# A small vision tower on eight cores: attention scores by strips of 32 rows, the embedding by pairs of tiles, and a new order of the steps

## The chip, the cores and the metric

One Trainium2 chip, all 8 of its cores. Each core computes 8 of the 64 images with all the weights; there is no exchange between cores. The metric is the device time of one execution, in microseconds, of the slowest core.

## What is computed

A transformer of two blocks on 64 images of 96x96 pixels, cut into 16x16 patches: 36 patches and a class token, 37 rows of width 192. All in float32, cut here to what matters:

```
h = patches @ W + b + positions                       (768 -> 192)
h = h + attention0(layernorm(h))                      12 heads of 64, causal softmax, biases
h = h + bitlinear_ffn(layernorm(h))                   integers of 8 bits by -1, 0, 1; hidden 512, silu gate
h = h + attention1(layernorm(h))                      12 heads of 16, rotated q and k,
                                                      weights = (erf(q.k / 4) + 1) under the causal mask,
                                                      divided by their sum
x = layernorm(h)*g + b;  x = x' + attention2(x)       12 heads of 16, softmax, no causal mask
out = h + x + moe(layernorm(x))                       8 experts, 192 -> 768 -> 192, gelu, the best 2 of 8
```

"The last two attentions" are attention1 and attention2, with heads of 16.

## The kernel before, in words

**Tiles.** Two images make a tile of R = 74 rows, four tiles (i = 0 to 3) make a core's N = 296 rows, and two tiles a half (148 columns). The accumulators are one PSUM tensor `ps` of 8 banks: tile i owns banks 2i and 2i+1, half h banks 4h to 4h+3.

**Order.** Each engine runs its steps in the order of a text written out by hand, `ORDER` (lines 53 to 91): a token `name.12` calls the step `name` for tile (or half) 1 and then 2. Engines meet only at semaphores. On TensorE the order also holds `keep_NAME_i.n`: `keep` (L727 to L731) waits until bank space is free and runs n 128x128 products of ones that nobody reads. There are 73 of those in the order before and 103 in the new one. Every product in float32 shows as two records of the profile (a weight load and a matmul twice), so 73 fillers are the x146 of L731.

**Head of the kernel.** SyncE's queue issues the loads in program order: the image `xp` in three parts (L330), the first attention's weights `w1`, the masks, the weights `win` and `wout` of the bitlinear layers (L338, L339), and more. ScalarE's queue issues the embedding's weights `wtok` in three parts (L823). TensorE embeds all four tiles from each part as it comes (L468 to L473), VectorE adds positions and bias (L1084; `posb` at L1054 waits for the bias on GpSimd's queue), GpSimd computes 1/sqrt (L384, L386), `turn1` transposes (L485), ScalarE copies to `xf` (L827), and `qk0` (L495, L496) projects queries and keys of a half. `val0` (values of a tile, L499, L500) waits for the copied rows of tile 3. ScalarE's `magnitude` (L837) sums |win| and |wout| and waits for both; behind it in ScalarE's order stand `rready` (L982), which waits for the router's tables, and `exp0.0`, which the transposes `turn0.0` (L558) wait for.

**The bitlinear stage.** VectorE normalises (`rows`), finds the largest values and the scales (`scale1`, `scale2`, L1187 to L1194), rounds (`int1`, `int2`), gates (`gated`, L1221; `root2`, L1228). `residual0` writes `rq` (L1165) for GpSimd's 1/sqrt.

**Attention1.** `proj1` (half) projects k, swapped k, q and v with 32 columns a head: q in 16, its swapped partner in the other 16, so that 4 heads fill 128 rows. VectorE multiplies k by the cosines (L1256), and q by a table that is zero outside the head's own 32 rows, so that `Qz1` holds each head's query in 128 rows, 96 of them zero (L1264, three operations of 592 columns a half). `scores1` (tile) is 4 products a tile over all 128 rows (L675). Then `erf1` (ScalarE, L963), `weigh1` (VectorE, L1276), `weight1` (L638), `norm1` (L1283 to L1289), `oturn1` (L646), `oproj1` (L653), `res1`, `x1`, `y5`.

**Attention2.** `proj2` (half), then ScalarE spreads q in the same way with four operations a half (L970), `scores2` (tile) puts a mask into two banks (L696) and adds 12 products over 128 rows (L699), `softmax2` takes the maxima (L1115) and subtracts them (L1121), `exp2` (L861), `turn2` (L558), `turn2_out` (L866), `weight2` (L638), `norm2`, `oturn2`, `oproj2`, `res2`, `y6` (L1073, L1077), `turn6`, `low6`, `logits` (L714), `resid` (L724).

**Experts.** After the order, `up` (L770) and `down` (L779 to L786) of 8 experts run on TensorE; this part isn't touched.

## Time and profile before

| | us |
|---|---|
| median of 3 runs of the kernel before | 248.68 (248.55 to 251.02) |
| the profiled execution, its own time | 250.44 |
| its span, on core 2, the slowest | 248.6 |
| spans of cores 0 to 7 | 246.9, 243.0, 248.6, 244.5, 243.3, 242.3, 240.3, 245.3 |
| mean granted TensorE clock, core 2 and core 6 | 0.958 and 0.970 of full speed |

The span runs from a core's first to its last instruction; 1.8 us of the profiled execution lie outside it. All rows of the next section but one group are of core 2.

### The profile page before, as it was taken

Reading aid. Unit: us, or ns where it says so; the run is one execution under the profiler, and the core shown is the slowest. Engines: PE = TensorE matmul, PEld = TensorE weight load, DVE = VectorE, ACT = ScalarE, POOL = GpSimd, SP = SyncE. Lnnn points to the kernel's source line nnn. Section 1 sums busy time; section 2 is a strip of 40 time slices with the busy share of each in tenths; the row PEclk is TensorE's granted clock in tenths of the full one; section 3 lists DMA queues with packets and bytes.
Section 4 is the critical chain, followed back from the end, with each engine's and each line's share of the span. In section 5 each row is a group of like instructions: output and inputs, shape, how many; then the busy total and the mean of one; then the engine's idle time right before and its main releaser. Section 6 shows DMA issues by size and latency. Waiting matters only on the chain.

```text
span 248.6 us, 4880 instructions; the slowest of 8 cores (240.3 to 248.6 us)
## 1 busy us (share of the span) xinstructions
PE 231.2 (93%) x1868; PEld 208.6 (84%) x1868; DVE 160.5 (65%) x371; ACT 125.2 (50%) x271; POOL 99.1 (40%) x133
## 2 busy tenths in 40 slices
...
GB/s 141 203 248 298 148 280 262 272 0 4 204 23 0 3 0 4 0 40 185 0 3 0 0 3 3 0 127 99 0 0 73 151 221 157 67 5 0 0 0 39
DMA packets 6703, 20.28 MB, mean 82 GB/s; under 512 B 1335, under 2 KB 3143, under 8 KB 6360
## 3 DMA queue, kind: packets, MB, share of 16 engines
...
q0 software_dynamic: 384, 0.84, 2.4%
q10 hardware_dynamic: 432, 0.59, 0.9%
...
HBM read 19.74 MB, written 0.23 MB: 80 GB/s over the span
## 4 chain that ended last, share of the span: by engine, by line
PE 64%; DVE 13%; DMA 7%; SPq 6%; POOL 4%; issue 3%; ACT 2%; DVEq 0%; POOLq 0%; ACTq 0%
PE ps L770 14%; DMA select_in<-in_select_dram 7%; PE ps L495 5%; PE ps L496 5%; PE ps L779 3%; PE ps L638 3%; PE ps L570 3%; PE ps L558 3%; PE ps L780 3%; PE ps L786 3%; PE ps L784 3%; PE ps L785 3%; PE ps L731 2%; PE ps L499 2%; PE ps L500 2%
## 5 line engine op out<-in xcount | busy, mean ns | idle before, releaser
L432 POOL TENSOR_TENSOR e1l<-est,e1h 128x768 fp32r<-128x768 f32 x16 | 30.4, 1914 | 61.1 <-ACT e1h L940 61.1
L1387 DVE TENSOR_TENSOR gl<-graw,gh 128x296 fp32r<-128x296 f32 x48 | 39.3, 819 | 6.6 <-ACT gh L1029 5.8
L770 PE MATMUL ps<-xT,e1h 128*128 128x296 f32 x144 | 36.6, 318 | 0.0
L770 PE MATMUL ps<-xT,e1l 128*128 128x296 f32 x96 | 29.0, 313 | 0.0
L1029 ACT CAST gh<-graw 128x296 fp32r<-128x296 f32 x48 | 21.0, 438 | 13.0 <-PE ps L786 9.0
L770 PEld LDWEIGHTS ps<-xT,e1h 128*128 128x128 f32 x144 | 26.6, 203 | 0.2 <-issue 0.2
L495 PE MATMUL ps<-xf,w 128*128 128x148 f32 x108 | 24.4, 310 | 0.7 <-ACT xf L827 0.7
L1380 DVE TENSOR_TENSOR graw<-graw,ps 128x296 f32<-128x296 f32 x48 | 21.6, 453 | 3.6 <-PE ps L797 3.6
L1023 ACT ACTIVATE graw<-ps 128x296 f32<-128x296 f32 x48 | 19.9, 414 | 7.6 <-PE ps L770 7.6
L496 PE MATMUL ps<-xf,w 128*128 128x148 f32 x108 | 23.5, 301 | 0.0
L731 PE MATMUL ps<-ones 128*128 128x128 f32 x146 | 20.9, 286 | 0.0
L770 PEld LDWEIGHTS ps<-xT,e1l 128*128 128x128 f32 x96 | 19.5, 203 | 0.0
L495 PEld LDWEIGHTS ps<-xf,w 128*128 128x128 f32 x108 | 18.4, 205 | 1.2 <-ACT xf L827 1.0
L731 PEld LDWEIGHTS ps<-ones 128*128 128x128 f32 x146 | 18.5, 196 | 0.3
L496 PEld LDWEIGHTS ps<-xf,w 128*128 128x128 f32 x108 | 18.2, 202 | 0.0
L438 POOL TENSOR_TENSOR e<-est,e 128x384 fp32r<-128x384 f32 x16 | 17.4, 1090 | 0.0
L940 ACT CAST e1h<-est 128x768 fp32r<-128x768 f32 x16 | 13.2, 832 | 6.1 <-DVE wq_out L1143 3.5
L384 POOL TENSOR_TENSOR vare<-mv,eps_ln 74x1 f32<-74x1 f32 x20 | 5.3, 265 | 26.6 <-DVE mv L1061 26.4
L779 PE MATMUL ps<-gh,e 128*128 128x296 f32 x48 | 15.3, 319 | 0.0
L861 ACT ACTIVATE prob<-prob 74x444 f32<-74x444 f32 x16 | 8.7, 570 | 12.0 <-DVE prob L1121 12.0
L1115 DVE TENSOR_REDUCE peak<-ps 74x12 f32<-74x888 f32 x8 | 8.6, 1071 | 9.4 <-PE ps L543 7.2
L638 PEld LDWEIGHTS ps<-V,Pt 74*74 74x74 f32 x192 | 13.7, 147 | 0.9 <-DVE Pt L1276 0.7
...
## 6 DMA issues: line engine op xcount, KB each, us to landing
...
win_in<-in_win_dram SPq DMA_DIRECT2D x1, 1024.0 KB, 10.2
...
```

What stands on the lines that cost most here:

```text
L432: nc.gpsimd.tensor_tensor(e1l[:, c, :], raw, e1h[:, c, :].bitcast(F32), ALU.subtract).then_inc(W["el"], 1)
L438: nc.gpsimd.tensor_tensor(e2[:, k, D + K1:2 * D], raw[:, :, 0:K0], e2[:, k, 0:K0].bitcast(F32), ALU.subtract).then_inc(W["el"], 1)
L495: nc.tensor.matmul(ps[:, bank, a:a + HALF], w[:, 0, c:c + 128], xf[:, 0, at], start=True, stop=False)
L496: return nc.tensor.matmul(ps[:, bank, a:a + HALF], w[:, 1, c:c + 128], xf[:, 1, at], start=False, stop=True)
L638: mm = nc.tensor.matmul(ps[0:R, 2 * i, n * (HE + 1):(n + 1) * (HE + 1)], Pt1[:, i, n * R:(n + 1) * R], V1[:, i, n, :], start=True, stop=True)
L731: nc.tensor.matmul(ps[:, bank, 0:128], ones[:, :], ones[:, :], start=True, stop=True)
L770: mm = nc.tensor.matmul(ps[:, 2 + j % 4, 0:N], wt, xT[:, k, :], start=(n == 0), stop=(n == 4))
L779: nc.tensor.matmul(ps[:, 1, 0:N], w2[:, k, K0:D + K1], high, start=False, stop=False)
L1023: nc.scalar.activation(graw[:, j % RING, :], ps[:, 2 + j % 4, 0:N], ACT.Gelu).then_inc(X["gelu"], 1)
L1029: nc.scalar.copy(gh[:, j % 3, :], graw[:, j % RING, :]).then_inc(X["gh"], 1)
L1380: nc.vector.tensor_tensor(graw[:, j % RING, :], graw[:, j % RING, :], ps[:, 6 + j // FM % 2, 0:N], ALU.mult).then_inc(X["gate"], 1)
L1387: nc.vector.tensor_tensor(gl[:, j % 3, :], graw[:, j % RING, :], gh[:, j % 3, :].bitcast(F32), ALU.subtract).then_inc(X["gl"], 1)
```

## The change

1. Scores of attention1 and attention2 go by strips of 32 rows: a head's q and k stand in the same 32 rows, so each product takes its own 32 rows of `KT1` and `QT1` (12 products of 74 columns a tile), and the four strips of a half write to four banks. Both tiles of a half are done in one step (`strip1`, `strip2`), so `erf1`, `softmax2`, `weight1` and `turn2` wait for both tiles. `Qz1` becomes `QT1`: one VectorE operation a half in attention1, one ScalarE copy in attention2. A half's masks in attention2 are four products, as before.
2. The image is loaded by pairs of tiles: two parts for tiles 0 and 1 with `wtok` in two parts, one part for tiles 2 and 3 behind half of the keys' and queries' weights. `embed.1` is a step of TensorE's order, `sum1` and `y1` of VectorE's, `rstd1` of GpSimd's.
3. `rq` and `dscale` move from VectorE to GpSimd (`root1`, `dsc1`, `dsc2`).
4. `V1` and what follows it lie at another address (over expert slot 3); the load `quarter` goes, `rope_q` is a quarter of its size.
5. All four orders are new.

```diff
 ORDER tensor
-qk0.0 turn1.23 scores0.0 val0.01 turn0.0 scores0.1 qk0.1 turn0.1 quant.0 keep_turn0_0.1 val0.23 scores0.2
-weight0.01 scores0.3 turn0.2 oturn0.0 weight0.2 oproj0.0 turn0.3 oturn0.12 weight0.3 oproj0.1 oturn0.3 rturn.0
-oproj0.2 up.0 oproj0.3 rturn.1 keep_oturn0_2.2 up.1 rturn.2 keep_oturn0_3.4 up.2 keep_oturn0_3.94 hturn.0
-keep_oturn0_3.2 down.0 keep_oturn0_3.4 hturn.1 keep_oturn0_3.2 down.1 rturn.3 keep_up_2.2 up.3 keep_up_2.7
-turn3.01 proj1.0 hturn.23 keep_up_2.3 down.23 scores1.01 turn3.23 keep_down_2.8 weight1.0 proj1.1 weight1.1
-oturn1.0 scores1.2 oproj1.0 oturn1.1 scores1.3 oproj1.1 weight1.2 keep_oturn1_0.5 weight1.3 oturn1.2
-keep_oturn1_0.2 oproj1.2 turn5.01 keep_oturn1_0.2 oturn1.3 proj2.0 oproj1.3 turn5.2 scores2.01 keep_oturn1_2.6
-turn5.3 turn2.0 proj2.1 turn2.1 weight2.0 scores2.2 weight2.1 scores2.3 turn2.2 oturn2.01 keep_weight2_0.4
-weight2.2 turn2.3 oproj2.01 weight2.3 oturn2.2 keep_oturn2_0.2 turn6.0 oproj2.2 oturn2.3 turn6.1 logits.0
-oproj2.3 resid.0 logits.1 keep_oturn2_2.3 resid.1 turn6.2 keep_oturn2_2.1 resid.2 turn6.3 logits.2 resid.3
-logits.3
+embed.1 qk0.0 turn1.2 scores0.0 turn1.3 scores0.1 val0.01 turn0.01 qk0.1 quant.0 weight0.01 val0.23 oturn0.0
+scores0.23 oturn0.1 oproj0.0 turn0.2 oproj0.1 turn0.3 weight0.23 rturn.0 oturn0.2 keep_oturn0_1.2 oturn0.3
+oproj0.23 up.0 rturn.1 keep_oproj0_1.3 up.1 keep_oturn0_2.4 rturn.2 keep_oturn0_3.91 up.2 rturn.3
+keep_oproj0_3.5 up.3 keep_up_0.2 hturn.0 keep_up_0.6 hturn.1 down.01 keep_up_2.98 turn3.01 keep_up_2.1 hturn.2
+proj1.0 down.2 hturn.3 strip1.0 down.3 keep_hturn_2.6 turn3.2 keep_down_2.5 weight1.0 turn3.3 weight1.1 proj1.1
+oturn1.01 keep_weight1_0.2 oproj1.01 strip1.1 keep_oturn1_0.8 weight1.23 keep_oturn1_0.2 oturn1.2
+keep_oturn1_0.2 oturn1.3 oproj1.2 turn5.0 oproj1.3 turn5.1 keep_oturn1_0.2 proj2.0 turn5.2 keep_oturn1_1.2
+strip2.0 turn5.3 keep_oturn1_2.2 proj2.1 turn2.0 strip2.1 weight2.0 turn2.1 keep_turn2_0.5 turn2.2 weight2.1
+oturn2.0 keep_turn2_1.4 turn2.3 oproj2.0 oturn2.1 weight2.23 oturn2.2 oproj2.12 keep_oturn2_0.4 oturn2.3
+keep_oturn2_0.2 oproj2.3 turn6.0 keep_oturn2_0.1 turn6.1 keep_oturn2_0.6 turn6.2 logits.0 turn6.3 logits.1
+resid.012 logits.23 resid.3
 ORDER vector
-y5.2 res1.3 x1.3 softmax2.0 y5.3 softmax2.1 norm2.0 softmax2.2 norm2.1 softmax2.3 norm2.2
-res2.01 y6.01 norm2.3 low6.0 res2.2 low6.1 res2.3 y6.23 low6.23
+y5.2 x1.3 y5.3 softmax2.0123 norm2.012 res2.01 norm2.3 res2.2 y6.01 res2.3 low6.0 y6.23 low6.123
 ORDER scalar
-qk0_out.0 turn1_out.23 magnitude.0 rready.0 exp0.0 turn0_out.0 exp0.1 qk0_out.1
+qk0_out.0 turn1_out.2 magnitude.0 turn1_out.3 exp0.0 rready.0 exp0.1 turn0_out.01 qk0_out.1
...
+        def strips(i):
+            return ps[0:R, 4 * (i // 2):4 * (i // 2) + 4, i % 2 * 3 * R:(i % 2 + 1) * 3 * R]
...
-            for c in range(3):
-                sp.dma_start(xp[:, 2 * c:2 * c + 2, :], t["x"][:, 2 * c:2 * c + 2, :]).then_inc(IN[f"x{c}"], 16)
+            for c in range(2):
+                sp.dma_start(xp[:, 0, 3 * c:3 * c + 3, :], t["x"][:, 0, 3 * c:3 * c + 3, :]).then_inc(IN[f"x{c}"], 16)
...
                 if c == 1:
+                    sp.dma_start(xp[:, 1, :, :], t["x"][:, 1, :, :]).then_inc(IN["x2"], 16)
                     sp.dma_start(mask_in[:, :], t["masks"]).then_inc(IN["masks"], 16)
...
+            def embed(half):
+                for c in range(2):
+                    if half == 0:
+                        pe.wait_ge(IN[f"x{c}"], 32)
+                    elif c == 0:
+                        pe.wait_ge(IN["x2"], 16)
+                    for i in range(2):
+                        for k in range(3 * c, 3 * c + 3):
+                            mm = nc.tensor.matmul(ps[0:R, 4 * half + 2 * i, 0:D], xp[:, half, k, cols(i)], wtok[:, k, :],
+                                                  start=(k == 0), stop=(k == NK - 1))
+                        if c == 1:
+                            mm.then_inc(TK["done"], 1)
...
+            def strip_products(half):
+                for s in range(2):
+                    for c in range(3):
+                        for strip in range(4):
+                            yield (4 * half + strip, (3 * s + c) * R, slice(2 * HE * strip, 2 * HE * (strip + 1)), c,
+                                   cols(2 * half + s))
+
+            def scores1(half):
+                pe.wait_ge(A1["qz"], half + 1)
+                pe.wait_ge(A1["kt"], half + 1)
+                pe.wait_ge(A1["vo"], half + 1)
+                for bank, a, rows, c, at in strip_products(half):
+                    mm = nc.tensor.matmul(ps[0:R, bank, a:a + R], KT1[rows, c, at], QT1[rows, c, at], start=True, stop=True)
                 mm.then_inc(A1["s"], 1)
...
+            def scores2(half):
...
+                for strip in range(4):
+                    nc.tensor.matmul(ps[0:R, 4 * half + strip, 0:HR], query_rows[:, 1, :], key_cols[:, :], start=True, stop=False)
+                for bank, a, rows, c, at in strip_products(half):
+                    mm = nc.tensor.matmul(ps[0:R, bank, a:a + R], QT1[rows, c, at], KT1[rows, c, at], start=False,
+                                          stop=(a == 5 * R))
                 mm.then_inc(A2["s"], 1)
...
-                for n in range(4):
-                    nc.scalar.activation(
-                        Qz1[:, 2 * half:2 * half + 2, :, :].rearrange("p s (c n) r -> p s c n r", n=4)[:, :, :, n, :],
-                        ps[:, 4 * half, 0:3 * HALF].rearrange("p (c s r) -> p s c r", c=3, s=2), ACT.Identity,
-                        scale=quarter[:, n:n + 1]).then_inc(A2["qz"], 1)
+                nc.scalar.copy(QT1[:, :, half_cols(half)], ps[:, 4 * half, 0:3 * HALF].rearrange("p (c r) -> p c r", c=3)
+                               ).then_inc(A2["qz"], 1)
...
-                for g in range(3):
-                    nc.vector.tensor_tensor(Qz1[:, 2 * half:2 * half + 2, 4 * g:4 * g + 4, :],
...
+                nc.vector.tensor_tensor(QT1[:, :, half_cols(half)].rearrange("p c (s r) -> p c s r", s=2),
+                                        ps[:, 4 * half, 0:3 * HALF].rearrange("p (c s r) -> p c s r", c=3, s=2),
+                                        rope_q[:, :].unsqueeze(1).unsqueeze(1).to_broadcast([128, 3, 2, R]), ALU.mult
+                                        ).then_inc(A1["qz"], 1)
```

## Rows read from the trace of the kernel before

**Rows 1.** The page: busy time of each engine; the chain that ended last, by engine.
```profile
PE 231.2 (93%) x1868; PEld 208.6 (84%) x1868; DVE 160.5 (65%) x371; ACT 125.2 (50%) x271; POOL 99.1 (40%) x133
...
PE 64%; DVE 13%; DMA 7%; SPq 6%; POOL 4%; issue 3%; ACT 2%; DVEq 0%; POOLq 0%; ACTq 0%
```

**Rows 2.** Windows: stretch, length, busy us (instructions) PE PEld DVE ACT POOL, clock, DMA, GB/s.
```profile
35.30:48.60 13.30, 13.29 (x101) 12.53 (x101) 4.02 (x6) 4.29 (x11) 0.00 (x0) 0.69 0.93 310
...
75.00:91.00 16.00, 14.82 (x119) 12.28 (x116) 14.57 (x47) 9.70 (x23) 5.44 (x12) 1.00 0.00 1
...
114.60:128.50 13.90, 12.81 (x107) 11.13 (x105) 9.81 (x30) 3.07 (x7) 4.75 (x10) 0.89 0.02 6
...
170.80:181.00 10.20, 10.20 (x55) 9.81 (x55) 4.91 (x22) 4.56 (x13) 1.02 (x1) 0.71 0.00 0
```

**Rows 3.** Timeline of core 2, the head: start us, length us, engine, line.
```profile
12.01 0.35 DVE L1054 TENSOR_TENSOR posb<-posb,bo_t 74x192 f32<-74x192 f32 x1 [10.99 <-DMA bo_t<-in_tok_b_dram]
...
12.01 2.82 PE L473 MATMUL ps<-wtok,xp 128*74 128x192 f32 x16 [0.41 <-DMA wtok<-in_wtok_dram]
...
16.93 0.52 PE L495 MATMUL ps<-xf,w 128*128 128x148 f32 x2 [0.37 <-ACT xf L827]
...
30.47 1.91 ACT L837 ACTIVATE wq_in<-win_in 128x2048 bf16<-128x2048 f32 x1 [5.91 <-DMA wout_in<-in_wout_dram]
...
35.31 1.70 PE L558 MATMUL ps<-ident,prob 74*74 74x74 f32 x12 [4.16 <-ACT prob L861]
```

**Rows 4.** Timeline of core 6, the same two steps.
```profile
24.52 1.91 ACT L837 ACTIVATE wq_in<-win_in 128x2048 bf16<-128x2048 f32 x1 [0.68 <-DMA wout_in<-in_wout_dram]
...
30.48 1.04 PE L558 MATMUL ps<-ident,prob 74*74 74x74 f32 x12
```

**Rows 5.** Chain of waits, core 2: start us, us, PE line, records.
```profile
59.30 0.95 PE ps L543 x24
...
105.52 1.55 PE ps L638 x24
...
147.85 0.80 PE ps L699 x12
```

**Rows 6.** Timeline of core 2, scores and fillers on PE.
```profile
98.68 3.16 PE L675 MATMUL ps<-Qz,KT 128*74 128x296 f32 x16
...
147.45 0.40 PE L696 MATMUL ps<-key_cols,query_rows 71*74 71x444 f32 x1
...
79.52 3.06 PE L731 MATMUL ps<-ones 128*128 128x128 f32 x26
```

**Rows 7.** Timeline of core 2, the spreading of the queries.
```profile
95.98 2.12 DVE L1264 TENSOR_TENSOR Qz<-ps,rope_q 128x592 f32<-128x592 f32 x3
...
130.50 2.19 ACT L970 ACTIVATE Qz<-ps,quarter 128x444 f32<-128x444 f32 x4 [1.47 <-PE ps L496]
```

**Rows 8.** Groups of VectorE's instructions by line and shape.
```profile
L1194 DVE TENSOR_SCALAR dscale<-amaxc,w 74x1 f32<-74x1 f32 x8 | 1.6, 203 | 0.0
...
L1165 DVE TENSOR_SCALAR rq<-mv 74x1 f32<-74x1 f32 x4 | 0.6, 150 | 0.1
...
L1073 DVE SCALAR_TENSOR_TENSOR y<-x,mv,gains 74x192 f32<-74x192 f32 x8 | 3.6, 446 | 0.0
```

**Rows 9.** Timeline of core 2, attention2 and the end of the orders.
```profile
128.50 0.70 PE L495 MATMUL ps<-xf,w 128*128 128x148 f32 x2
...
136.74 1.04 DVE L1115 TENSOR_REDUCE peak<-ps 74x12 f32<-74x888 f32 x1
...
137.82 1.14 DVE L1121 TENSOR_TENSOR prob<-ps,peak 74x444 f32<-74x444 f32 x2
...
140.75 0.46 PE L495 MATMUL ps<-xf,w 128*128 128x148 f32 x2
...
163.10 0.22 DVE L1287 RECIPROCAL rden<-ps 74x12 f32<-74x12 f32 x1
...
170.67 0.84 PE L770 MATMUL ps<-xT,e1h 128*128 128x296 f32 x2
```

More of the change, by code:

```diff
@@ L90 @@
+        low2.0123 hx.0 rstd6.0 hx.1 rstd6.12 hx.23 rstd6.3 second.0
     """,
@@ L387, in root_var @@
                                         ).then_inc(LN[i]["rstd"], 1)
-            for i in range(T):
+            for i in range(2):
                 root_var(L1, i)
@@ L739, in _ @@
                         ("up", 2 * i + 1, (F["sg"], i + 1)), ("hturn", 2 * i, (F["q2T"], i + 1)),
-                        ("down", 2 * i + 1, (F["res"], i + 1)), ("scores1", 2 * i + 1, (A1["erf"], i + 1)),
+                        ("down", 2 * i + 1, (F["res"], i + 1)), ("strip1", 2 * i + 1, (A1["erf"], 2 * (i // 2) + 2)),
                         ("weight1", 2 * i, (A1["o"], i + 1)), ("oturn1", 2 * i + 1, (A1["oto"], i + 1)),
-                        ("oproj1", 2 * i, (A1["res"], i + 1)), ("scores2", 2 * i + 1, (A2["less"], 2 * i + 2)),
+                        ("oproj1", 2 * i, (A1["res"], i + 1)), ("strip2", 2 * i + 1, (A2["less"], 4 * (i // 2) + 4)),
                         ("turn2", 2 * i + 1, (A2["pt"], 2 * i + 2)), ("weight2", 2 * i, (A2["o"], i + 1)),
@@ L1078, in affine, with embedded @@
                                                ALU.mult, ALU.add).then_inc(LN[i]["y"], 1)
[L1081 to L1089 removed]
+            def embedded(i):
+                dve.wait_ge(TK["done"], i + 1)
+                nc.vector.tensor_tensor(h[:, i, :], ps[0:R, 2 * i, 0:D], posb[:, :], ALU.add).then_inc(vector_own, own_v.one())
+                dve.wait_ge(vector_own, own_v.n)
+                ln_stats(L1, i, h)
+            for i in range(2):
+                embedded(i)
+            for i in range(2):
+                ln_apply(L1, h, y, i)
             def keys_out0(half):
@@ L1124, in softmax_in, with softmax2 @@
                                             ALU.subtract).then_inc(A["less"], 1)
+            def softmax2(i):
+                dve.wait_ge(A2["s"], i // 2 + 1)
+                scores = strips(i).rearrange("p b (n r) -> p b n r", n=3)
+                nc.vector.tensor_reduce(peak[:, i, :].rearrange("p (b n) -> p b n", b=4), scores, AX.X, ALU.max
+                                        ).then_inc(vector_own, own_v.one())
+                dve.wait_ge(vector_own, own_v.n)
+                if i >= 2:
+                    dve.wait_ge(A2["turn"], 2 * (i - 1))
+                for b in range(2):
+                    nc.vector.tensor_tensor(prob1[:, i % 2, b * HR:(b + 1) * HR].rearrange("p (b n r) -> p b n r", b=2, n=3),
+                                            scores[:, 2 * b:2 * b + 2, :, :],
+                                            peak[:, i, 6 * b:6 * b + 6].rearrange("p (b n) -> p b n", b=2).unsqueeze(3)
+                                            .to_broadcast([R, 2, 3, R]), ALU.subtract).then_inc(A2["less"], 1)
             def quant_mean(_):
```

158 lines of the change are left out of this document (65 added, 93 removed).

## The prediction

> **What bounds the kernel now.** I read the page first. TensorE is busy 93% of the span and holds 64% of the chain that ended last [rows 1]. That alone says little, because 73 filler products stand in TensorE's order and count as busy. So next I cut the span into windows and asked in each which engine has no slack [rows 2]. From 75 to 91 us, the bitlinear stage, VectorE works 14.57 of 16.0 us and TensorE's time is largely filler: VectorE is the bound. From 114.6 to 128.5 neither is full (VectorE 9.81 of 13.9) and the clock is 0.89: waits bind. Third, the timeline of the head [rows 3]. TensorE stood idle 4.16 us before 35.31, where the transposes waited for ScalarE's exponential; ScalarE had waited 5.91 us for `wout` until 30.47. The granted clock then was 0.69 over 13.3 us [rows 2], a mixture of the two levels 1.2 and 2.4 GHz, which costs about 13.3 x 0.31 = 4.1 us. Core 6, whose `wout` came at 24.52, started the same transposes at 30.48 with no idle time before them [rows 4]; it is the fastest core. The metric is thus core 2's, and its head is a late load. From 170.67 [rows 9] the experts run on TensorE at a pace that the change doesn't touch, apart from the clock at their beginning (0.71 over 10.2 us, some 3.0 us lost [rows 2]). So the question is when the experts begin, and in which clock.
>
> **The change, stage by stage.** I compare stretches between marks on core 2.
>
> *Scores.* Attention1 takes 16 records for two tiles in 3.0 us (3.16 with the last one's tail), attention2 a mask and 12 records of 0.80 us a bank, about 1.0 us together [rows 5, 6]: 2 x 3.0 + 8 x 1.0 = 14.0 us in the kernel. The new steps are 4, with 48 records each of 32 rows by 74 columns. The nearest row is attention0's, which already goes by two strips of 64 rows: 24 records in 0.95 us, 39.6 ns each [rows 5]. Without strips, records with 74 columns of weights take 64.6 ns (24 in 1.55 us) even where only 17 columns move [rows 5]. I take 39.6: 1.9 us a step, and 2.9 with four masks of 0.24. The ends are 64.6 (no overlap) and 15.4 (a quarter of 61.7, at which the 12 records of 0.80 nearly run). Sum after: 2 x 1.9 + 2 x 2.9 = 9.6, so 4.4 us less work; how much of it counts depends on the place.
>
> *Head, -0.9 us.* `embed.1` now stands ahead of `qk0.0`: 24 records at 2.82/16 = 0.17 us are 4.0 us. The first pair is embedded by about 11, but `posb` waits for its load until 12.01, so VectorE starts some 0.6 us earlier than now and no more. `embed.1` runs from 15.9 to 19.8 and `qk0.0` begins 2.9 us later than its 16.93 [rows 3]. On core 2 that is covered: TensorE has to wait for `wout` anyway. But `val0` needs tile 3's copied rows, and that copy now stands behind `magnitude` on ScalarE; it can't run before 30.47 + 3.2 us. So `val0.01` (5.2 us, done by 31.15 now) starts at 33.7, and what is ahead of it instead is `scores0.1` (1.4). TensorE reaches the state of 35.31 at 33.7 + 5.2 - 1.4 = 37.5: +2.2 us if the clock falls again as now. Against it, TensorE now idles early, from 11 to 14.9, as long as the 4.16 us that took the clock down; if it falls there, `embed.1` and `qk0.0` fill the wait for `wout`, the second idle is short, and the 4.1 us after 35.3 are saved: -1.9. I take -0.9, nearer to the second, as the early idle is certain. On core 6 the head loses about 5 us, which brings it to below core 2 still.
>
> *Bitlinear stage, -0.5.* Eight `dscale` (0.20 each) and four `rq` (0.15) leave VectorE [rows 8]; overlapped as they are, they cost about 0.12 and 0.08: 1.3 us. GpSimd, busy 5.44 of 16.0 here [rows 2], takes them; nothing else waits behind them but other small roots. Ends 0 and -1.3, since VectorE will wait for `oproj0.2` once. I take -0.5.
>
> *Attention1, first half, -2.7.* From `scores1.0` at 98.68 [rows 6] to `weight1.0` at 105.52 [rows 5] pass 6.8 us. After: the step can start 1.1 earlier (three fillers and one `down` less ahead of it; the queries are one operation of about 0.55 instead of 2.12 [rows 7], so they are there in time), then 1.9, `down.3` 0.35, eleven fillers at 3.06/13 = 0.235 [rows 6] are 2.6, two transposes 0.3: 5.2 - 1.1 = 4.1. `erf` and the mask product on the pair take about 1.9 and 1.1 and end under the fillers.
>
> *Attention1 to `proj2.0`, -0.9.* 13.9 us now, of which the clock's 0.89 costs 1.5 [rows 2]. After, the chain is the step (ended 3.9 after the first transposes), one `erf`, then VectorE's list for both tiles, about 7.4, then 0.9: 13.2. Ends 0 and -1.5; I take -0.9.
>
> *Attention2, -2.8.* Now `softmax2.0` starts at 136.74, 8.2 us after `proj2.0` at 128.50, and `proj2.1` at 140.75, 12.2 after it, since `oproj1.3` and its VectorE steps follow `proj2.0` [rows 9]. After, they precede it, and `proj2.1` starts at 4.6 + 0.5 + 2.9 + 0.3 = 8.3: -3.9. The second pair's scores take 2.9 for 4.0: -1.1. The wait that is added: `turn2` of the first tile needs the second tile's 1.04 + 1.14 us on VectorE [rows 9], with `weight2`, and through them ScalarE's copies, queued behind it: +2.2. ScalarE's four operations of 2.19 us [rows 7] become one of 0.55, hidden in the first half behind the values' products.
>
> *Tail, +0.8.* `norm2.3` at 163.10 to the experts at 170.67 is 7.6 us [rows 9]. In the new list `y6.01` stands behind `norm2.3` and not ahead of it: four operations of 0.41 to 0.45 [rows 8], about 1.7, of which half lies in present waits.
>
> *Clock at the experts' start, -1.0.* There are 13 fillers behind `oproj2.2` for 6 now. Ends 0 and -3.0.
>
> Moved loads: masks come behind the second image part, and are needed only at `scores0`; `quarter` and three quarters of `rope_q` go, far from any wait.
>
> **Sum:** -0.9 - 0.5 - 2.7 - 0.9 - 2.8 + 0.8 - 1.0 = -8.0. The profiled execution took 250.44 (span 248.6 and 1.8 around it), so 242.4; the median of the runs is 1.76 below it, so 240.7.
>
> The Trainium skill bears on the price of a strip. The row says 39.6 ns a record for two strips. "TensorEngine Tiling (Array Packing)", Theoretical Speedup, promises up to 4x for a contraction of 32, which is the rival below; its Key Properties say that a change of tiling mode drains the engine, which speaks against strips in short bursts. "TensorE: Matmul & The Clock Gate", Part 1, gives about 25 ns as the least distance of two matmuls; by that the sum would be 192 x 14.6 ns = 2.8 us lower, 237.9.
>
> **Rivals.**
> 1. *Strips overlap fourfold.* 15.4 ns a record: 192 x 24.2 ns = 4.6 us less, 236.1. For: two strips gave 64.6/39.6 = 1.6. Against: that is already short of 2, and each record still has its own weight load.
> 2. *The head takes its part back.* `val0` behind `magnitude` costs +2.2, not -0.9, and the clock falls at the router as now: +3.1 + 1.0, so 244.8. For: ScalarE's order is strict and `wout` is late [rows 3]. Against: the clock's fall at 35 us has a cost now that would be gone.
> 3. *Slower: TensorE's own stream is the bound.* Its place is 98 to 163 us and the bitlinear stage, where it is nowhere idle for long. If the fillers stand on the path, 30 more at 0.235 are +7.0; strips give -4.4, `embed.1` ahead of `qk0.0` +2.9: +5.5, so 254.2. It decides from the point where real products and fillers between two waits outlast VectorE's chain. For: 93% busy [rows 1]. Against: VectorE's 14.57 of 16.0 [rows 2].
>
> **How the numbers follow.** Forecast 52%, rival 1 13%, rival 2 23%, rival 3 12%. 1% (2.5 us) is about what a measurement of this kernel can tell from none. The forecast and rival 1 are faster by more; of rival 2, 13 parts are and 10 within 1%; of rival 3, 3 within and 9 slower: 78, 13, 9. The forecast's own range is 237 to 244. The strips' ends alone are 236.1 and 245.5; with rival 2 and the clock the range is 235.5 to 247.5, and leaves out rival 3 and the best of rival 1.
>
> **What would show it.** Right: `strip1` with 48 records in about 1.9 us, `strip2` in 2.9; `val0` starting right behind ScalarE's sums near 33.7 on the late cores; `proj2.1` about 8.3 us after `proj2.0`; experts from about 163.7 on the slowest core. Wrong: `qk0.0` not before 22 and `val0.3` ending past 59; `weight1.0` waiting for fillers that end after the mask product; a `proj2.1` held by `softmax2.1`.

## The result and the profile after

The changed kernel takes 255.37 us (median of 5 runs, 255.20 to 256.76) beside 250.62 for the kernel before on the same chip: a ratio of 1.0234, 95% interval 1.0172 to 1.0296. It is slower; 240.7 had been forecast, with 247.5 as the upper end. The prediction was wrong. Some executions of any of these kernels are several per cent slower, with some of the cores at a lower clock (one of the five of the kernel before took 273.35 us); the ratios leave such executions out, and so are not quotients of the medians beside them.

From the page of the kernel after, the two lines that answer to [rows 1]:

```profile
PE 233.6 (92%) x1992; PEld 210.7 (83%) x1992; DVE 159.0 (63%) x355; ACT 121.3 (48%) x265; POOL 99.7 (39%) x145
...
PE 74%; DVE 12%; DMA 4%; ACT 3%; POOL 3%; issue 3%; DVEq 0%; ACTq 0%; POOLq 0%
```

TensorE is as full as before, again for the reason that 103 fillers count as work. The page can't say where the time went. I therefore cut the execution of every core at the first product of each projection and of the experts, and took the median of the eight cores for each stretch (us; they need not add up to the median of the spans). The last column is experiment 1, the changed kernel with one edit in its order. The last row ends with the last record of TensorE:

| stretch | before | after | high1 late |
|---|---|---|---|
| start to `qk0.0` | 16.6 | 20.6 | 20.9 |
| `qk0.0` to `qk0.1` | 18.4 | 17.1 | 17.1 |
| `qk0.1` to `proj1.0` (bitlinear) | 49.5 | 52.6 | 52.6 |
| `proj1.0` to `proj1.1` | 15.9 | 20.3 | 14.3 |
| `proj1.1` to `proj2.0` | 21.9 | 21.2 | 21.3 |
| `proj2.0` to `proj2.1` | 12.2 | 7.9 | 7.9 |
| `proj2.1` to experts | 31.2 | 34.1 | 31.7 |
| experts to the last record | 73.6 | 72.8 | 72.9 |

Four stretches are longer: the head (the first two rows together) by 2.7 us, the bitlinear stage by 3.1, the first half of attention1 by 4.4, and the one from `proj2.1` to the experts by 2.9. `proj2.0` to `proj2.1` is shorter by 4.3, as forecast. First the strips, from the timeline of core 6 after (start us, length us, engine, line, records):

```profile
97.98 1.03 PE L705 MATMUL ps<-QT,KT 32*74 32x74 f32 x48 [0.24 <-ACT V L980]
98.95 0.52 PE L643 MATMUL ps<-wq_out,q2T 128*74 128x192 bf16 x4
```

48 records take 0.97 us until the next product starts, 20.2 ns each. The four strips of 32 rows overlap 64.6/20.2 = 3.2 times, against 1.6 for two strips in [rows 5]. The scores thus fell from 14.0 us to about 5.8 (4 x 0.97, and 8 masks of 0.24), where I had 9.6: the work itself was saved, and more of it than forecast.

Then the loss of 4.4 us. Three names are needed for it. `y3.3` is VectorE's step that normalises the rows of tile 3, which `proj1.1` needs. `high1` are ScalarE's roundings of the weights of expert 1, in four pieces; `low1` is GpSimd's difference between the weights and their rounded form, piece by piece behind `high1`. `turn3_out` copies the transposed rows for `proj1.1`. The timelines of VectorE, GpSimd and TensorE of core 6 after, from 100 to 112 us:

```profile
100.71 1.07 DVE L1310 SCALAR_TENSOR_TENSOR Pt<-Pt,allowed 74x888 f32<-74x888 f32 x1
102.22 5.12 DVE L1091 TENSOR_SCALAR y<-h,mv,rstd 74x192 f32<-74x192 f32 x1 [0.44 <-POOL rstd L389]
107.27 1.07 DVE L1310 SCALAR_TENSOR_TENSOR Pt<-Pt,allowed 74x888 f32<-74x888 f32 x1
...
100.91 1.27 POOL L389 TENSOR_TENSOR rstd<-vare,halfneg 74x1 f32<-74x1 f32 x1
102.16 3.57 POOL L445 TENSOR_TENSOR e1l<-est,e1h 128x768 fp32r<-128x768 f32 x2
105.70 0.58 POOL L450 TENSOR_TENSOR e<-est,e 128x192 fp32r<-128x192 f32 x1
106.25 0.98 POOL L451 TENSOR_TENSOR e<-est,e 128x384 fp32r<-128x384 f32 x1
...
102.19 1.72 PE L662 MATMUL ps<-V,Pt 74*74 74x17 f32 x24
107.40 0.35 PE L504 MATMUL ps<-ident,y 74*128 74x74 f32 x2 [3.50 <-DVE y L1091]
108.48 3.19 PE L662 MATMUL ps<-V,Pt 74*74 74x17 f32 x24 [0.73 <-DVE Pt L1310]
```

The row to see is the second, `y3.3`. The same instruction takes 0.38 us elsewhere; here it takes 5.12, on all eight cores, and ends 0.1 us behind the fourth of GpSimd's instructions in a row. GpSimd began at 102.16, VectorE 0.06 later. TensorE then stands 3.50 + 0.73 us, and does its next 24 narrow products in 3.19 us instead of 1.72, at the lower level of the clock. The windows of core 6 show 0.50, or 1.2 GHz, for those 3 us and 0.72 over 10.5 us (columns as in [rows 2]):

```profile
38.60:91.20 52.60, 50.43 (x462) 42.40 (x459) 37.98 (x97) 27.01 (x55) 15.69 (x34) 1.00 0.18 71
91.20:111.50 20.30, 15.82 (x179) 15.06 (x179) 12.11 (x17) 7.78 (x13) 8.56 (x10) 0.91 0.01 2
...
108.50:111.50 3.00, 3.00 (x24) 3.00 (x25) 0.53 (x2) 0.00 (x0) 0.00 (x0) 0.50 0.03 5
...
108.50:119.00 10.50, 10.50 (x70) 10.36 (x71) 3.13 (x8) 0.00 (x0) 2.04 (x3) 0.72 0.01 2
...
132.70:140.60 7.90, 7.81 (x98) 6.91 (x96) 4.39 (x13) 2.01 (x6) 2.67 (x7) 1.00 0.01 2
140.60:176.50 35.90, 34.65 (x342) 31.84 (x341) 19.20 (x51) 18.10 (x42) 12.40 (x19) 0.85 0.11 40
```

The kernel before had the small form of this. Its timeline of core 2:

```profile
101.43 1.85 DVE L1065 TENSOR_SCALAR y<-h,mv,rstd 74x192 f32<-74x192 f32 x1 [0.55 <-POOL rstd L386]
103.20 1.07 DVE L1276 SCALAR_TENSOR_TENSOR Pt<-Pt,allowed 74x888 f32<-74x888 f32 x1
...
101.36 1.80 POOL L432 TENSOR_TENSOR e1l<-est,e1h 128x768 fp32r<-128x768 f32 x1
```

One piece of `low1` lay there, since only `high1.0` stood ahead of `erf1` on ScalarE. The new order has `high1.0123` ahead of `turn3_out.23`, so three pieces (the four instructions above) are ready for GpSimd when VectorE comes to `y3.3`. I had not weighed this row.

The Trainium skill describes what is seen: "SBUF — State Buffer", section "SBUF: two separate sides", says that GpSimd shares a port pair with those VectorE instructions that run in a mode with two ports, or that read two inputs from SBUF while GpSimd reads there; the pair is locked, not divided, and whoever comes first has it for its whole instruction. The trace agrees in both directions: behind the mask product at 100.71 GpSimd's `rstd`, elsewhere 0.55 us, takes 1.27. The trace goes further in one point: VectorE was let in after four GpSimd instructions, not after one.

### The profile page after: what moved, and what is told of

It is laid out like the page before. It is cut to its first block, busy times and chain, and to the rows that moved or that the text cites. A ratio compares the mean times of both kernels' runs of the same rounds, so it can differ in the third digit from the quotient of the medians.

```text
span 252.8 us, 5123 instructions; the slowest of 8 cores (247.5 to 252.8 us)
## 1 busy us (share of the span) xinstructions
PE 233.6 (92%) x1992; PEld 210.7 (83%) x1992; DVE 159.0 (63%) x355; ACT 121.3 (48%) x265; POOL 99.7 (39%) x145
## 4 chain that ended last, share of the span: by engine, by line
PE 74%; DVE 12%; DMA 4%; ACT 3%; POOL 3%; issue 3%; DVEq 0%; ACTq 0%; POOLq 0%
PE ps L799 13%; PE ps L514 6%; PE ps L515 6%; PE ps L662 4%; DMA bo_t<-in_tok_b_dram 4%; PE ps L808 3%; PE ps L518 3%; PE ps L519 3%; PE ps L809 3%; PE ps L813 3%; PE ps L814 3%; PE ps L815 3%; PE ps L581 2%; PE ps L677 2%; DVE y L1091 2%
## 5 line engine op out<-in xcount | busy, mean ns | idle before, releaser
L1421 DVE TENSOR_TENSOR gl<-graw,gh 128x296 fp32r<-128x296 f32 x48 | 39.6, 826 | 6.2 <-ACT gh L1055 5.3
L799 PE MATMUL ps<-xT,e1h 128*128 128x296 f32 x144 | 35.1, 307 | 0.0
L760 PE MATMUL ps<-ones 128*128 128x128 f32 x206 | 29.3, 289 | 0.0
L799 PE MATMUL ps<-xT,e1l 128*128 128x296 f32 x96 | 27.9, 304 | 0.0
L760 PEld LDWEIGHTS ps<-ones 128*128 128x128 f32 x206 | 26.4, 199 | 0.4
L799 PEld LDWEIGHTS ps<-xT,e1h 128*128 128x128 f32 x144 | 25.6, 196 | 0.2 <-issue 0.2
L514 PE MATMUL ps<-xf,w 128*128 128x148 f32 x108 | 23.8, 303 | 0.0
L515 PE MATMUL ps<-xf,w 128*128 128x148 f32 x108 | 23.1, 297 | 0.0
L662 PE MATMUL ps<-V,Pt 74*74 74x17 f32 x192 | 15.1, 226 | 1.0 <-DVE Pt L1310 1.0
L662 PEld LDWEIGHTS ps<-V,Pt 74*74 74x74 f32 x192 | 14.7, 159 | 1.3 <-issue 0.9
L808 PE MATMUL ps<-gh,e 128*128 128x296 f32 x48 | 15.3, 320 | 0.0
L856 ACT COPY xf<-ps 128x148 f32<-128x148 f32 x12 | 3.4, 284 | 23.5 <-PE ps L504 23.5
L504 PE MATMUL ps<-ident,y 74*128 74x74 f32 x32 | 6.2, 264 | 8.9 <-DVE y L1091 8.6
```

Of the source, the lines that this page charges most:

```text
L514: nc.tensor.matmul(ps[:, bank, a:a + HALF], w[:, 0, c:c + 128], xf[:, 0, at], start=True, stop=False)
L515: return nc.tensor.matmul(ps[:, bank, a:a + HALF], w[:, 1, c:c + 128], xf[:, 1, at], start=False, stop=True)
L662: mm = nc.tensor.matmul(ps[0:R, 2 * i, n * (HE + 1):(n + 1) * (HE + 1)], Pt1[:, i, at * R:(at + 1) * R], V1[:, i, n, :], start=True, stop= ...
L760: nc.tensor.matmul(ps[:, bank, 0:128], ones[:, :], ones[:, :], start=True, stop=True)
L799: mm = nc.tensor.matmul(ps[:, 2 + j % 4, 0:N], wt, xT[:, k, :], start=(n == 0), stop=(n == 4))
L808: nc.tensor.matmul(ps[:, 1, 0:N], w2[:, k, K0:D + K1], high, start=False, stop=False)
```

## Experiments

All kernels ran beside the kernel before. Ratios are to it. They ran in four groups, each on a chip of its own: experiments 1 to 4; 5, 6, 8 and 13; 7, 9, 12 and 15; 10, 11 and 14. Between groups the ratios compare, not the times.

**1. `high1` late (on the changed kernel), main cause.**

```
 scalar: ... hturn_out.3 erf1.01
-high1.0123 turn3_out.23
+turn3_out.23 high1.0123
```

> Edit: the changed kernel with ScalarE's casts of expert 1 (high1) moved behind the two copies turn3_out.23, so that GpSimd's subtractions for expert 1 start after VectorE's y3.3. Theory P (in the changed kernel y3.3 took 5.12 us because GpSimd ran four tensor operations in a row beside it, and TensorE then idled 3.5 us and lost its clock): y3.3 back to about 0.4 us, proj1.1 about 4.5 us earlier, its clock stays at full, time 248 to 250 us for 255.4, ratio to before about 0.99 to 1.00. Theory H (the embedding by pairs is the loss): the time stays within 1 us of the changed kernel, ratio 1.02. Theory S (both tiles of a pair in one step is the loss): the same, ratio 1.02.

248.50 us, ratio 0.983 (0.969 to 0.997), beside 1.023 for the changed kernel. `y3.3` is back, in the timeline of core 6:

```profile
102.65 0.38 DVE L1091 TENSOR_SCALAR y<-h,mv,rstd 74x192 f32<-74x192 f32 x1 [0.44 <-POOL rstd L389]
```

The stretch `proj1.0` to `proj1.1` is 14.3 us, 6.0 less than in the changed kernel, and no other stretch up to `proj2.1` moves by more than 0.4; the one from `proj2.1` to the experts falls by 2.4, at a clock of 1.00 on six cores, for three in the changed kernel. This edit alone takes the loss away. Whether it makes the change a gain is not settled: experiment 9, whose two stretches from `qk0.1` to `proj1.1` add up to the same (66.8 us for 66.9), has a ratio of 1.001.

**2. The old embedding (on the changed kernel).** `xp`, its loads, `embed`, `sum1`, `y1`, `rstd1` and the order of the head as before:

```
-embed.1 qk0.0 turn1.2 scores0.0 turn1.3 scores0.1 val0.01
+qk0.0 turn1.2 turn1.3 scores0.0 scores0.1 val0.01
```

> Edit: the changed kernel with the embedding, its loads and its places in the orders as before; all else as changed. Theory H: qk0.0 starts near 16.5 us instead of 18 to 24 and val0 near 27 instead of 29 to 35, so 3 to 5 us less: 250 to 252 us, ratio about 1.005. Theories P and S: at most 1 us less, ratio 1.02, since the wait for the sums of wout would only be uncovered.

255.61 us, ratio 1.018 (1.008 to 1.028), beside 1.023 (1.017 to 1.030). The two first stretches together fall from 37.7 us to 35.8 in the profile; in the time this can't be told from nothing.

**3. Both.**

> Edit: the changed kernel with both edits, high1 late and the old embedding. If P and H each hold and are independent, their gains add: 243 to 246 us, ratio 0.97 to 0.985. If the head's gain is taken back by the later wait, the ratio is that of high1 late alone, 0.99 to 1.00. Theory S: above 1.01.

247.69 us, ratio 0.983 (0.976 to 0.991). The ratio is that of experiment 1, so the old embedding adds nothing that the time shows here either. In the profiles the head is 2.2 us shorter than in experiment 1 (35.9 for 38.1), and the stretch from `proj2.1` to the experts 3.7 longer (35.5 for 31.7).

**4. Strips alone (on the kernel before).** The new `scores`, `QT1`, `erf`, `softmax2` and the pair's waits, in the old orders:

```
-scores1.01 ... scores1.2 ... scores1.3 ... scores2.01 ... scores2.2 weight2.1 scores2.3
+strip1.0   ... strip1.1            ... strip2.0   ... strip2.1 weight2.1
```

> Edit: the kernel before with the strips and their pairs of tiles alone (products, queries in one operation, waits for both tiles), the old embedding, the old orders with strip1 and strip2 at the places of the first of the replaced steps, 73 fillers, dscale and rq on VectorE. Theory S (the pairing costs more than the strips save): slower than before, ratio 1.00 to 1.02. Theories P and H: strips are worth 14.0 us of scores for 4 x 0.97 + 8 x 0.24 = 5.8, some 4 to 6 us on the path: 243 to 246 us, ratio 0.975 to 0.985.

267.83 us, ratio 1.056 (1.037 to 1.075). This was a miss, further than theory S had it, and taught most about the change: with less work on TensorE the kernel is 5.6% slower. From `proj1.0` on all four stretches up to the experts are longer: 18.0, 25.6, 14.4 and 39.3 us for 15.9, 21.9, 12.2 and 31.2. The timeline of core 7 shows where TensorE now stands, and the window behind it what that costs (`proj2.1` to the experts):

```profile
144.12 0.35 PE L488 MATMUL ps<-ident,y 74*128 74x74 f32 x2 [2.32 <-DVE y L1087]
146.29 1.66 PE L565 MATMUL ps<-ident,prob 74*74 74x74 f32 x12 [1.82 <-DVE prob L1146]
...
164.06 1.20 PE L565 MATMUL ps<-ident,prob 74*74 74x74 f32 x8 [2.88 <-DVE prob L1146]
```

```profile
147.70:190.40 42.70, 39.82 (x308) 37.85 (x305) 16.61 (x42) 15.41 (x38) 12.97 (x19) 0.58 0.09 33
```

The zero-padded products had covered VectorE's time, for the softmax above all. Without them, and with the wait for both tiles of a pair, TensorE idles three times for 1.8 to 2.9 us and goes at a clock of 0.58 through a stretch that took 32.8 us at 0.85 in the kernel before on that core. How much of this is the missing cover and how much the pair's wait is not shown: no version has strips by single tiles. The strips by pairs need another order than the old one.

**5. `low1` late on GpSimd alone (on the changed kernel).** Is it GpSimd, or ScalarE's four casts ahead of the copies?

```
-gpsimd: ... rstd3.23 low1.012 keys1.1 low1.3
+gpsimd: ... rstd3.23 keys1.1 low1.0123
```

> The changed kernel with GpSimd's low1.0 to low1.2 moved behind keys1.1; ScalarE's order stays that of the changed kernel, with high1.0123 ahead of turn3_out.23. This parts two readings of the gain of the run with high1 late. Theory G (VectorE's y3.3 was held by GpSimd's run of low1 steps): y3.3 takes 0.3 to 0.5 us on all cores, proj1.0 to proj1.1 falls from 20.3 us (median of the cores) to 16 or less, and the time is 250 us or less. Rival A (the cost was ScalarE's: its four high1 steps stood ahead of the copies that TensorE waits for, and VectorE's 5.12 us is a symptom): the stage stays at 18 us or more, since ScalarE still does high1 first. Both can hold in part: with ScalarE's order unchanged, each high1 step is 0.83 us per piece ahead of turn3_out.2, and what is left above 14.3 us (the run with high1 late) is ScalarE's share; I expect 14.5 to 16.

250.75 us, ratio 1.008 (0.999 to 1.017). `y3.3` on core 6:

```profile
99.32 0.38 DVE L1091 TENSOR_SCALAR y<-h,mv,rstd 74x192 f32<-74x192 f32 x1 [0.45 <-POOL rstd L389]
```

It takes 0.37 to 0.38 us on all cores and `proj1.0` to `proj1.1` 14.3, as with `high1` late: the 6.0 us of that stretch are GpSimd's, and ScalarE's casts cost nothing there. The next stretch pays 2.6 us (23.9 for 21.3): `rstd4` now waits behind all of `low1`.

**6. `high1` late in the kernel before.**

```
-high1.0 erf1.01 turn3_out.23 high1.123
+erf1.01 turn3_out.23 high1.0123
```

> The kernel before with one edit: ScalarE's high1.0 no longer ahead of erf1.0, but high1.0123 behind turn3_out.23. In the kernel before y3.2 took 1.85 us beside one low1 step on all cores. If the same hold cost the kernel before something too, y3.2 falls to 0.4 us, proj1.0 to proj1.1 falls from 15.9 to 14.4 us and the time by 1 to 2 us (ratio 0.992 to 0.996). Rival: in the kernel before that wait was covered by TensorE's other work (weight1.0 and fillers), and the time does not change (ratio 0.998 to 1.002); or the four casts, now nearer to the copies of oturn1 and turn5, take it back.

248.90 us, ratio 1.000 (0.992 to 1.008). The stretch falls from 15.9 to 14.5 us, as expected, and the stretch from `proj2.1` rises from 31.2 to 32.8 at a lower clock. So the small form cost nothing that could be had back by this alone.

**7. Another form of `y3` (on the changed kernel).** A two-input instruction in place of `tensor_scalar`:

```
-nc.vector.tensor_scalar(dst, src, mean, rstd, subtract, mult)
+nc.vector.scalar_tensor_tensor(dst, src, mean, rstd.to_broadcast([R, D]), subtract, mult)
```

> The changed kernel, all its orders as they are, with y3 written by another VectorE instruction: in place of a tensor_scalar (h minus the mean, times rstd, both as scalars) a scalar_tensor_tensor that reads rstd as a second, broadcast input from SBUF. The result is the same. It parts two readings of the 5.12 us that y3.3 took beside GpSimd's run. Theory F (the hold belongs to the form: tensor_scalar from SBUF to SBUF in its fast mode is what is shut out): y3.3 takes 0.4 to 0.5 us, proj1.0 to proj1.1 falls from 20.3 to 14.5 to 16 us and the time to 247 to 250 us without any order changed. Rival R (any VectorE instruction that reads two inputs from SBUF is held as well while GpSimd reads SBUF): y3.3 stays at 3 us or more and the stage at 18 us or more. In between (held for one GpSimd instruction only, up to 1.9 us) the stage would be 15.5 to 17.5.

255.09 us, ratio 1.020 (1.007 to 1.032). Timelines of VectorE and GpSimd, core 6:

```profile
103.60 5.22 DVE L1092 SCALAR_TENSOR_TENSOR y<-h,mv,rstd 74x192 f32<-74x192 f32 x1 [0.44 <-POOL rstd L389]
...
103.54 3.56 POOL L445 TENSOR_TENSOR e1l<-est,e1h 128x768 fp32r<-128x768 f32 x2
107.07 0.58 POOL L450 TENSOR_TENSOR e<-est,e 128x192 fp32r<-128x192 f32 x1
107.62 0.98 POOL L451 TENSOR_TENSOR e<-est,e 128x384 fp32r<-128x384 f32 x1
```

Held just as long. The hold doesn't hang on this one form. Of what was tried only the order helps; `y3` on another engine was not tried.

**8. Tile 3's work behind `y3` (on experiment 1), the bitlinear stage.**

```
-vector: gated.3 root2.3 scale2.2 res_f.01 scale2.3 y3.01 int2.2
+vector: scale2.2 res_f.01 y3.01 gated.3 root2.3 scale2.3 int2.2
```

> The run with high1 late, and tile 3's gated.3, root2.3 and scale2.3 on VectorE moved behind y3.01 again (and what answers to them on ScalarE and GpSimd), as in the kernel before. Theory V: the Bitlinear stage (qk0.1 to proj1.0, 52.6 us against 49.5) is bound by VectorE, which in the changed kernel does 0.74 + 0.69 + 0.68 us of tile 3 and about 0.5 of its scale ahead of y3.0: the stage falls to 49.8 to 50.6 us and the whole by 2 us, ratio to the kernel before 0.970 to 0.980, if y3.2 and y3.3 hide what is moved. Rival T: TensorE's own stream with 13 more fillers sets the stage: it stays within 0.5 us of 52.6, with TensorE's waits for y3.0 turned into none. Rival S: the work moved behind y3.01 makes down.3 and y3.3 later by as much, and proj1.1 starts at the same time as in the run with high1 late: stage 50, the next 16.5 to 17, the time unchanged.

252.77 us, ratio 1.012 (1.003 to 1.022); the stage 55.5 us. A miss by my own edit: with tile 3's work gone, `scale2.2` waits 2.35 us for GpSimd's root (it had been the cover), and `hturn.2`, ahead of `proj1.0` on TensorE, waits 2.79 us.

**9. The same, whole.** `res_f.01 y3.01` ahead of both scale steps, and `proj1.0 hturn.2` on TensorE:

> The run with high1 late, and the order of the kernel before around the Bitlinear stage's end, this time whole: on VectorE res_f.01 and y3.01 directly behind int2.1, with tile 3's gated work and both of its scale steps behind them, and on TensorE proj1.0 ahead of hturn.2, so that neither engine waits for a scale that is not ready (the run with tile 3 behind had scale2.2, which waited 2.35 us for GpSimd's root, still ahead of y3, and hturn.2, which waited 2.79 us, ahead of proj1.0). Theory V (VectorE's row of work ahead of y3.0 sets the stage): 52.6 us falls to 48.5 to 50 and the time by 2 us or more against the run with high1 late (248.5): 244.5 to 247. Rival T (TensorE's row with 13 more fillers sets it): 52 or more. Rival S: the stage falls, but what was moved behind y3.01 delays down.2, down.3 and y3.3, and the next stage rises from 14.3 by as much.

249.38 us, ratio 1.001 (0.997 to 1.006); the stage 51.6 us, the next 15.2. That is more than the 48.5 to 50 us expected, and the next stretch rises from 14.3 by 0.9: together they are what they were in experiment 1, as rival S had it. TensorE came to `turn3.01` straight out of its fillers (timeline of core 0):

```profile
83.89 3.99 PE L760 MATMUL ps<-ones 128*128 128x128 f32 x34
87.71 0.42 PE L504 MATMUL ps<-ident,y 74*128 74x74 f32 x4
```

**10. The same, 8 fillers less** (`keep_up_2.98` to `keep_up_2.9`).

> The run with y3 first, with 8 of the 17 fillers ahead of turn3.01 left out. In that run TensorE reached turn3.01 out of its fillers at 50.7 us behind qk0.1, without a wait, while y3.0 had been there from 49.2 and y3.1 from 50.0; a filler is two records, 0.235 us. Theory T2 (once y3 comes first, fillers are the next thing late): qk0.1 to proj1.0 falls from 51.6 us to 50.7 to 51.0, where y3.1 holds it, and no further. Rival: the stage stays at 51.6, so ScalarE's copies or the loads set it. The time as a whole moves by 1 us at most.

247.91 us, ratio 0.996 (0.992 to 0.999); the stage 50.8 us, as expected, and `y3.1` is waited for again (0.47 us). So fillers were the next bound, for 0.8 us.

**11. The same, `up.0` ahead of `oproj0.23`, `gated.0` ahead of `res0.2`.**

> The same, and up.0 on TensorE ahead of oproj0.23, gated.0 on VectorE ahead of res0.2, gate_act.0 on ScalarE ahead of round1.2. In every run with the changed kernel's order VectorE stands empty 2.6 us there, waiting for oproj0.2, and then does rows and scales of tiles 2 and 3 ahead of the first gated, which begins 37.5 us behind qk0.1 against 34.9 in the kernel before. Theory V2 (VectorE's row is what the stage is made of, and this gap is the lost part of the 3.1 us): the gap falls below 1 us, y3.0 comes 1.5 to 2.1 us earlier, and with TensorE's fillers still 0 to 1 us in the way the stage takes 49 to 50 us, as in the kernel before (49.5). Rival: VectorE's time is fixed by a chain that goes through TensorE and ScalarE (rturn, up, the sums of squares), and the stage stays within 0.4 us of the run beside it.

251.67 us, ratio 1.006 (1.002 to 1.011); the stage 52.6 us on two cores at full clock and 54.1 to 56.0 on the others at 0.94 to 0.97. VectorE's wait for `oproj0.2` is gone (2.55 us in experiment 10), but `z` now waits 3.09 us for ScalarE's `sg` behind `up.0`. The edit put one wait in the place of another and made the stage longer, so the theory was not borne out.

**12. The output scales alone (on the kernel before).** `dscale` and `rq` on GpSimd, all orders as they were.

> The kernel before with one part of the change: the output scales of both Bitlinear layers and the variance sum of the rows are worked out by GpSimd, not VectorE, everything else and every order as before. My step was minus 0.5 us for the stage qk0.1 to proj1.0 (49.5 us). If it is right the stage is 48.5 to 49.3 us; rival: GpSimd's instructions take longer than VectorE's (0.27 to 0.55 us against 0.15 to 0.20) and stand between the roots that VectorE waits for, so that the stage is 49.5 to 51. The time as a whole: ratio 0.995 to 1.005 in either case.

248.41 us, ratio 0.998 (0.994 to 1.002); the stage 49.0 us for 49.5, on the cores at full clock. That term was right.

**13. The old first half (experiment 4's kernel with the new orders from `proj1.0` on, `high1` late).**

> The kernel before up to proj1.0 (embedding, head, Bitlinear stage and their orders as before, output scales on VectorE), then the changed kernel's strips and orders with high1 late. Theory: the change's parts add up by stage, and its gains lie behind proj1.0 while its losses lie ahead of it. From the medians of the cores: 16.6 + 18.4 + 49.5 us of the kernel before up to proj1.0, then 14.4 + 21.3 + 7.9 + 31.7 + 72.8 of the run with high1 late: 232.6 us against 240.3 of the kernel before and 239.6 of that run. So 7 to 8 us less than before: ratio 0.965 to 0.975, 242 to 245 us. Rival: the stages aren't separate, and an earlier start is taken back by loads (w3, rope, the first expert) or by the clock in the last attention, which differs between runs (31.7 to 35.5 us between proj2.1 and the experts): then 247 us or more.

244.67 us, ratio 0.981 (0.972 to 0.990). The windows of core 1, the fastest, from `qk0.1` on:

```profile
34.31:83.82 49.51, 48.02 (x444) 40.36 (x441) 38.41 (x102) 26.99 (x54) 13.60 (x20) 1.00 0.26 87
83.82:98.79 14.97, 14.96 (x189) 14.27 (x189) 10.19 (x28) 7.88 (x14) 4.51 (x9) 1.00 0.01 2
98.79:118.56 19.77, 19.52 (x203) 17.89 (x201) 12.14 (x35) 5.20 (x12) 11.15 (x17) 0.91 0.20 71
118.56:126.48 7.92, 7.83 (x98) 6.91 (x97) 4.37 (x13) 2.03 (x6) 2.24 (x6) 1.00 0.01 2
126.48:158.22 31.74, 30.23 (x343) 27.22 (x341) 18.85 (x49) 17.79 (x42) 12.37 (x19) 1.00 0.13 45
```

The gains do lie behind `proj1.0`. But the time is at the upper end of what was expected and the ratio just above it (0.975); on core 1 the clock is 1.00 in the last of these stretches, on four others 0.85 to 0.90.

**14. The same with the output scales on GpSimd.**

> The run with the old first half, and the output scales on GpSimd on top, which alone made the stage qk0.1 to proj1.0 49.0 us for 49.5. If the gains of the parts add up, the medians of the cores give 16.8 + 18.4 + 49.0 + 15.0 + 19.8 + 7.9 + 32.9 + 72.9 = 232.8 against 240.3 of the kernel before: a ratio of 0.970 to 0.983, at most 244.7 us. Rival: what is saved ahead of proj1.0 is given back later, as with 1.4 us of y3.2 in the kernel before: the half us can't be seen and the ratio is 0.978 to 0.985.

244.83 us, ratio 0.978 (0.970 to 0.986). Faster than the kernel before and the changed one; not to be told from experiment 13.

**15. Wide fillers among the narrow products (on experiment 13).**

```
-keep_down_2.5 weight1.0 turn3.3 weight1.1 ... weight1.23
+keep_down_2.5 weight1.0 keep_down_2.4 turn3.3 keep_down_2.4 weight1.1 ... weight1.2 keep_oturn1_0.6 weight1.3
```

> The run with the old first half, and 14 wide fillers more (128x128 by 128, 0.11 us each at full clock): 8 around turn3.3, between weight1.0 and weight1.1, and 6 between weight1.2 and weight1.3. In every run so far TensorE's clock fell to 0.50 behind two weighting steps in a row (48 records with 17 columns each), although the engine was busy throughout, and the stage proj1.1 to proj2.0 took 19.8 us at a clock of 0.91 or 21.4 at 0.84, where the one core that kept 1.00 took 18.1. Theory C (the fall follows those narrow products): the clock of the stage rises to 0.95 or more, the stage takes 18.1 plus 0.7 for its own fillers, 18.5 to 19.3, and the one ahead 15.0 plus 0.9: together 34.5 to 35.3 against 34.8 to 36.4, so a time within 1 us of that run (244.7), at most 1.5 less. Rival D (the fall is the chip's own and not tied to those products): clock 0.84 to 0.92 as before, both stages longer by their fillers, time 1 to 2 us more.

251.63 us, ratio 1.006 (1.000 to 1.012), where the same as in experiment 13 (0.981) was expected. One error was mine: a filler is two records and takes 0.235 us, so 3.3 us were added, not 1.5; `proj1.0` to `proj1.1` rises from 15.0 to 16.9. The clock did what theory C said: 1.00 on all eight cores from `proj1.1` to `proj2.0`, and the stretch took 19.5 us everywhere. But then it fell in the last attention, on seven cores (four in experiment 13); windows of core 6 for these two stretches:

```profile
105.11:124.60 19.49, 19.24 (x215) 18.00 (x213) 11.58 (x34) 4.25 (x11) 9.50 (x15) 1.00 0.20 71
...
132.51:171.84 39.33, 38.23 (x342) 35.51 (x341) 19.26 (x51) 17.87 (x42) 12.36 (x19) 0.76 0.10 36
```

and of experiment 1, where core 1 lost the clock in the earlier stretch and kept it in the later:

```profile
106.02:127.47 21.45, 21.20 (x204) 19.64 (x202) 12.15 (x35) 5.20 (x12) 11.15 (x17) 0.84 0.18 65
135.38:167.09 31.71, 30.21 (x342) 27.20 (x341) 18.83 (x49) 17.79 (x42) 12.37 (x19) 1.00 0.13 45
```

## Why the prediction was wrong

By the medians of the stretches the terms miss 15.3 us together: 7.1 in the first half of attention1, 3.6 in the head, 3.6 in the bitlinear stage, 1.0 from `proj2.1` to the experts.

- **Scores.** Mechanism right, size off: 9.6 us forecast, 5.8 measured. That is near rival 1's overlap (it took 15.4 ns a record, measured 20.2). The 25 ns that the prediction takes from the Trainium skill's "TensorE: Matmul & The Clock Gate", Part 1, as the least distance of two matmuls is undercut by these 20.2 ns too. Rival 1's time of 236.1 was as wrong as the forecast's, since work saved on TensorE is worth nothing where TensorE then waits, as in experiment 4.
- **Attention1, first half, -2.7: the step that failed.** From the first strip to `weight1.0` I had 5.2 us; it is 4.2 (97.98 to 102.19), so the chain that I followed was right. I stopped at `weight1.0`. The order moves three more `high1` pieces ahead of `turn3_out`, and with them two more pieces of GpSimd's `low1` beside `y3.3`; I costed the moved casts at nothing and named no cover. Measured: +4.4 us for the stretch, of which the hold, with the slow products behind it, is 6.0; -1.6 without it (experiments 1 and 5), still short of the -2.7.
- **Bitlinear stage, -0.5: failed.** The term that I named is right by itself (experiment 12). What I left out is the new order of the stage: +3.1 in place of -0.5. Of these 3.6 us, 1.0 is tile 3's work ahead of `y3.01` (experiment 9, where 0.9 came back in the next stretch), 0.8 fillers (experiment 10). Some 1.8 stay open (50.8 us in experiment 10, 49.0 in 12 and 14): they belong to the new order, but what in it makes them is not shown, and experiment 11 does not decide it.
- **Head, -0.9.** Wrong side: +2.7 by the medians, from 39.4 to 41.8 us for the last core to begin `qk0.1`. TensorE's early idle time, 4.05 us, did take the clock down in place of the later one, as the term said: 0.89 between 11 and 26 us, and 1.00 between 33 and 50, on core 6. But the term let the slow products fall into the wait for `wout` at no cost. They are `embed.1` itself, priced at 4.0 us. Cores 0 and 3:

```profile
14.44 4.07 PE L490 MATMUL ps<-wtok,xp 128*74 128x192 f32 x24
18.34 0.41 PE L514 MATMUL ps<-xf,w 128*128 128x148 f32 x2
...
17.87 6.91 PE L490 MATMUL ps<-wtok,xp 128*74 128x192 f32 x24
24.62 0.41 PE L514 MATMUL ps<-xf,w 128*128 128x148 f32 x2
```

  `embed.1` takes 3.9 us on core 0 and 5.1 to 6.8 on the other seven. On core 3, the last to begin `qk0.1`, `val0` then starts at 35.01 with no wait for ScalarE's copy: TensorE's own stream was the bound. Rival 2's +2.2 is nearer in size, but its path, `val0` behind `magnitude`, shows as a wait on cores 0 and 1 only (1.16 and 0.47 us). In the times, undoing the embedding showed nothing.
- **Attention1 to `proj2.0`, -0.9**: -0.7. The number is right, in part by luck: the clock there was 0.82 to 0.87, for 0.85 to 0.93 before, and a core that kept 1.00 took 18.1 us for the 21.2 (core 5 of experiment 9).
- **Attention2.** `proj2.1` follows `proj2.0` after 7.9 us where I had 8.3: right. The rest, the second scores, the pairing's wait and the tail, I had at +1.9 together (-1.1 + 2.2 + 0.8); it is +2.9 in the changed kernel and +0.5 with `high1` late, and the difference between these two is the clock. At full clock it is +1.8, in the windows of this stretch on core 2 before and core 3 after:

```profile
140.75:170.67 29.92, 28.10 (x307) 26.18 (x305) 17.51 (x44) 16.99 (x41) 12.81 (x19) 0.99 0.13 48
...
144.49:176.23 31.74, 30.23 (x343) 27.21 (x341) 18.85 (x49) 17.78 (x42) 12.36 (x19) 1.00 0.13 45
```

  That the sum fits is partly luck: the second scores fell by 2.1 us and not 1.1 (1.9 us for 4.0), so wait and tail cost some 1 us more than I had.
- **Clock at the experts' start, -1.0**: -0.8 (73.6 to 72.8 us for the last stretch). Right; the granted clock of its first 10.2 us is 0.70 to 0.83 on the cores before and 0.83 to 1.00 after. In the old order 4 fillers stand behind `oproj2.2`, not the 6 that I counted.
- **Rival 3** gave 254.2, very near the measured time. It was right in its direction and wrong in its place, and the number is luck: TensorE's stream was the bound at the end of the bitlinear stage, for 0.8 us once `y3` came earlier, and in the head of some cores; between `proj1.0` and `proj1.1` TensorE stood idle 4.2 us.

My chance of 9 in 100 for a slower kernel was too low because none of my ways named GpSimd, or what its instructions do to VectorE's. The forecast of the whole, a ratio of 0.968, was not reached by any version either; the best has 0.978.
